# First product by thirds of the channels, lower weights on VectorE, one row sum moved in the first step

## The chip, the cores and the metric

The kernel runs on all eight cores of one Trainium2 chip. The metric is the device time of the slowest core in microseconds, the median of several executions. Each core works on its own images, and no core waits for another.

## The reference, cut to what matters

`x` is (16, 32, 32, 384). Two residual blocks follow each other. The part that the change touches is the beginning of the first one, for one image:

```python
x = x + _L0_conv_ref(_gn(x), w_pw1, star_scale, star_bias, w1, b1, w2, b2, w_pw2)
x = x + _L1_conv_ref(_gn(x), ...)

def _L0_conv_ref(x, w_pw1, star_scale, star_bias, w1, b1, w2, b2, w_pw2):
    h = jnp.einsum('bhwc,cm->bhwm', x, w_pw1)          # 384 -> 768 channels
    h = star_scale * jnp.maximum(h, 0.0) ** 2 + star_bias
    f = jnp.fft.rfft2(h, axes=(1, 2), norm='ortho')
    ...                                                # two layers per frequency, softshrink
    y = jnp.fft.irfft2(fc, s=(H, W), axes=(1, 2), norm='ortho') + h
    return jnp.einsum('bhwm,mc->bhwc', y, w_pw2)
```

`_gn` is a group norm without weights. `_L1_conv_ref` is a 1x1 convolution to 16 channels, a gated mixture of four 3x3 stencils at four scales, and a 1x1 convolution back.

## The kernel before, in words

Each core runs six images one after the other (`NI` = 6): four only as far as the gate of the second block needs them, two to the end. `b` counts them from 0. An image has 1024 positions in `NT` = 8 tiles of 128, 384 channels in `KC` = 3 thirds of 128, and 768 hidden channels in two halves of 384 (`HM`).

The order of the work is written out by hand for each engine, and semaphores join the engines. For one image it is this.

**Norm.** VectorE takes the statistics of x (`bn`, L1129), TensorE averages them over groups (`group_mean`, L561), GpSimd takes the root (`rstd`, L1514). VectorE then writes the normed third `k` in fp32 (`normed`, L1169, two instructions), ScalarE copies it to its upper part (`normed_hi`, L947), and VectorE subtracts to get the lower part (`normed_lo`, L1176, counts `xn_ready`).

**First product.** `pw1(b, n)`, n from 0 to 15, makes tile n mod 8 of half n div 8: for each third k three matmuls of 384 columns, upper by upper (L577), upper by lower weights (L578) and lower by upper (L579), nine in all, into one of two banks of PSUM (`front_bank[n % 2]`). ScalarE takes the relu out of the bank (L900, counts `relu_sb`), GpSimd squares it in place (`square`, L1483), and for each pair of tiles VectorE makes sum and difference (`fold_rows`, L1052 and L1054, counts `hid_ready`).

**Transform.** `transform` (L588, eight matmuls recorded) needs all four pairs of its half. It writes `col_bank`, which are banks 4 and 5; ScalarE copies one (`fold_copy`, L913) and VectorE adds and subtracts (`fold`, L1062 and L1064), which frees the banks for the next transform. There are twelve transforms: six beside the products n = 8 to 13, and six in the later steps, two in each of u = 1, 2, 3 (`group_of`). VectorE and GpSimd finish the folds (`finish_fold`, L462 to L466).

**Steps.** Then come nine steps u = 0 to 8 with the two small layers (`layer1_x` L608, `layer1_y` L618, `layer2_x` from L638, `layer2_y` L651), and the product with `w_pw2` (L672 to L674). In images 1 to 5 the end of the image before (inverse transform, residual and its statistics for the second norm) is woven in. There VectorE does in step 0, after the statistic 0 of the image before: statistic 1 (`bn_x1(b - 1, 1)`), the last row sum `fold_rows(b, 15)`, statistics 2 to 5 and the aggregate (L1143). The second transform of step 1 waits for the fold of the first.

**Start of the program.** SP issues, in this order: thirds 0 and 1 of x, the averaging table, third 2 of x, third 0 of `w_pw1`, the two numbers `star`, thirds 1 and 2 of `w_pw1`, then the tables, stencils and the other constants. ScalarE copies the upper part of the three thirds of `w_pw1` (counts `split_hi`). GpSimd takes the root first and then makes the three lower parts `w_pw1_lo` (L1549, counts `w_pw1_sb`). After product n = 2 TensorE spreads `star` over the partitions (L816) and multiplies the stencils (L752) into banks 4 and 5. VectorE takes them out in `setup`, after the first row sum: the star copy (L1310), four tap products (L1313), the tap sum (L1316), and the scaling of the transform's table (L1320, L1321). Only then may TensorE run the first transform (`setup_dve` at 4).

Of the kernel before, what the change touches and what calls it, by code (L numbers as in the profile page):

```python
# [8 lines left out]
ALU = mybir.AluOpType  # L9
# [167 lines left out]
def build(nc, x, w_pw1, star, mlp1_in, mlp2_in, w_pw2, c1w, c1b, clw, clb, c2, gate_w, gate_b, tables, stencils, out, at):  # L177
    with ExitStack() as ctx:
# [10 lines left out]
        tail_bank = bank[2:4] + bank[6:8]  # L189
        stencil_bank, conv2_bank = bank[4:6], bank[6:8] + bank[0:2]  # L190
# [116 lines left out]
        average_in, star_in, w_pw1_sb = sem("average_in"), sem("star_in"), sem("w_pw1_sb")  # L307
# [248 lines left out]
        def _(pe):  # L556
# [6 lines left out]
            def pw1(b, n):  # L563

                m, t = divmod(n, NT)
                if n < 2:
                    ge(pe, pw2_sb, NP2 * b)
                else:
                    pe.wait_ge(relu_sb, 2 * NT * b + n - 1)
                o, cols = front_bank[n % 2][:, 0:HM], slice(m * HM, (m + 1) * HM)  # L570
                for k in range(KC):
                    if n == 0:
                        pe.wait_ge(xn_ready, KC * b + k + 1)
                    if (b, n) == (0, 0):
                        pe.wait_ge(w_pw1_sb, k + 1)
# [4 lines left out]
                i.then_inc(pw1_ps, 1)  # L580

# [167 lines left out]
            def stencil_weights(experts):  # L749

                for e in experts:
                    i = mm(bank[5][0:SK, e * KK * R:(e + 1) * KK * R], stencil_sb[0:KK * R, e * SK:(e + 1) * SK],  # L752
# [55 lines left out]
            def iteration(b):  # L808
# [3 lines left out]
                for n in range(NT):  # L812
                    pw1(b, n)
                    if not tail and n == 2:
                        pe.wait_ge(star_in, 16)
                        mm(bank[4][:, 0:2], ones[0:1, :], star_sb, start=True, stop=True).then_inc(setup_pe, 1)  # L816
                        pe.wait_ge(stencils_in, 16 * 2)
                        stencil_weights(range(E))
                for t in range(NT) if tail else ():
                    back(b - 1, t)  # L820
                for n in range(NT, 2 * NT):
                    pw1(b, n)
                    if (b, n) == (0, NT):
                        pe.wait_ge(setup_dve, 4)
# [44 lines left out]
            group_mean(0, around, chain1, gv1_ps, small_bank)  # L869
            for b in range(NI):  # L870
# [172 lines left out]
        def _(dve):  # L1043
# [263 lines left out]
            def setup():  # L1307

                dve.wait_ge(setup_pe, 2)
                v.tensor_copy(small[:, 2:4], bank[4][:, 0:2]).then_inc(setup_dve, 1)  # L1310
                for e in range(E):
                    rows_out = bank[5][0:SK, e * KK * R:(e + 1) * KK * R].rearrange("p (d o) -> p d o", o=R)
# [5 lines left out]
                dve.wait_ge(setup_dve, 3)  # L1318
# [288 lines left out]
```

## Time and profile before

| | us |
|---|---|
| median of 3 runs | 867.19 (867.14 to 867.3) |
| the profiled execution | 867.7 |
| its span, slowest core (core 2) | 865.9 |
| spans of all cores | 860.3 to 865.9 |
| busy on core 2: TensorE | 795.8 (92% of the span) |
| VectorE | 593.7 (69%) |
| GpSimd | 388.8 (45%) |
| ScalarE | 317.1 (37%) |

The profile is of one execution on the slowest core; times in its views are microseconds from the start of the span. PE is TensorE, PEld its weight loads, DVE VectorE, ACT ScalarE, POOL GpSimd, SP the engine that issues the DMAs. A number in brackets behind a row is the time that the engine stood before the instruction, and what ended it.

### The profile page before, as it was taken

The page shows a single profiled execution, that of the slowest core. Times are in us where ns is not written, and L with a number is a line of the kernel's source. Part 1 is how long each engine was busy: PE and PEld are TensorE (multiplying, and loading weights), DVE is VectorE, ACT ScalarE, POOL GpSimd, SP SyncE. Part 2 cuts the span into 40 slices and gives each one's busy share as a digit, 9 for nine tenths or more (in the row PEclk, how much of TensorE's full clock was granted, in tenths as well). Part 3 has the DMA queues.
Part 4 walks back from the last instruction along what each step waited for, and adds up shares of the span by engine and source line. Part 5 has one row for each costly group of instructions (what it writes and reads, how often), then busy time and mean ns, then how long its engine had stood idle before and what let it go on. Part 6 is the DMA issues. An engine that isn't in the chain of part 4 may idle for free.

```text
span 865.9 us, 13789 instructions; the slowest of 8 cores (860.3 to 865.9 us)
## 1 busy us (share of the span) xinstructions
PE 795.8 (92%) x5114; PEld 688.0 (79%) x5114; DVE 593.7 (69%) x1439; ACT 317.1 (37%) x639; POOL 388.8 (45%) x554
## 2 busy tenths in 40 slices
PE   0899989999999999999999999999996999987986
PEld 0787659998779997779997779997786997765953
DVE  5667775467977377869377878388876377973364
ACT  2344441434452334432425443425430334442112
POOL 3347555146564246563346453346462246563000
PEclk9998998999999999999999999999997999988988
DMA  8502100200300201201102102003100200300003
GB/s 236 99 11 77 33 7 14 73 7 14 104 15 16 73 7 48 72 17 28 57 14 86 34 18 77 1 14 93 27 21 0 74 7 20 98 20 10 8 0 145
DMA packets 20150, 38.45 MB, mean 44 GB/s; under 512 B 8532, under 2 KB 9748, under 8 KB 19956
## 3 DMA queue, kind: packets, MB, share of 16 engines
q1 hardware_dynamic: 20084, 37.58, 15.4%
q8 instruction: 41, 0.67, 0.3%
q14 instruction: 25, 0.20, 0.1%
HBM read 24.39 MB, written 3.15 MB: 32 GB/s over the span
## 4 chain that ended last, share of the span: by engine, by line
PE 68%; DVE 20%; POOL 5%; ACT 3%; issue 2%; DMA 1%; SPq 0%; DVEq 0%; ACTq 0%; POOLq 0%
PE bank L588 6%; PE bank L608 6%; PE bank L577 6%; PE bank L578 6%; PE bank L579 5%; PE bank L672 4%; PE bank L618 4%; PE bank L673 4%; PE bank L674 4%; PE bank L721 4%; PE bank L651 4%; PE bank L745 3%; PE bank L638 2%; DVE stat L1129 2%; DVE xn_lo L1176 2%
## 5 line engine op out<-in xcount | busy, mean ns | idle before, releaser
L1483 POOL TENSOR_TENSOR hid<-hid 128x384 f32<-128x384 f32 x96 | 85.6, 892 | 205.2 <-ACT hid L900 205.2
L1498 POOL TENSOR_TENSOR mid_lo<-mid,mid_hi 128x288 fp32r<-128x288 f32 (+1 forms) x144 | 113.7, 794 | 130.4 <-ACT mid_hi L928 127.9
L672 PE MATMUL bank<-w_pw_hi,mix_hi 128*128 128x384 f32 x288 | 105.2, 365 | 18.6 <-POOL mix_lo L1505 10.1
L577 PE MATMUL bank<-w_pw_hi,xn_hi 128*128 128x384 f32 x288 | 102.3, 355 | 9.3 <-DVE xn_lo L1176 9.3
L1505 POOL TENSOR_TENSOR mix_lo<-mix_soft,mix_hi 128x512 fp32r<-128x512 f32 x72 | 90.1, 1288 | 42.6 <-ACT mix_hi L939 42.6
L673 PE MATMUL bank<-w_pw_lo,mix_hi 128*128 128x384 f32 x288 | 101.2, 351 | 0.0
L674 PE MATMUL bank<-w_pw_hi,mix_lo 128*128 128x384 f32 x288 | 101.2, 351 | 0.0
L608 PE MATMUL bank<-spec,w 96*128 96x288 f32 (+1 forms) x384 | 100.1, 404 | 0.0
L578 PE MATMUL bank<-w_pw_lo,xn_hi 128*128 128x384 f32 x288 | 97.6, 339 | 0.0
L579 PE MATMUL bank<-w_pw_hi,xn_lo 128*128 128x384 f32 x288 | 97.4, 338 | 0.0
L900 ACT ACTIVATE hid<-bank 128x384 f32<-128x384 f32 x96 | 47.1, 491 | 131.8 <-PE bank L579 131.8
L588 PEld LDWEIGHTS bank<-tab,hid 128*128 128x128 f32 x576 | 75.0, 192 | 22.0 <-issue 16.0
L588 PE MATMUL bank<-tab,hid 128*128 128x136 f32 x576 | 83.4, 288 | 9.6 <-DVE mix L1064 6.9
L1052 DVE TENSOR_TENSOR hid<-hid 128x384 f32<-128x384 f32 x48 | 28.1, 585 | 86.4 <-POOL hid L1483 86.4
L608 PEld LDWEIGHTS bank<-spec,w 96*128 96x128 f32 x384 | 70.6, 192 | 16.0 <-issue 4.2
L672 PEld LDWEIGHTS bank<-w_pw_hi,mix_hi 128*128 128x128 f32 x288 | 57.4, 199 | 25.5 <-issue 8.7
L926 ACT ACTIVATE mid<-bank,bias1x 128x288 f32<-128x288 f32 (+1 forms) x96 | 46.8, 488 | 81.9 <-PE bank L608 81.9
L1091 DVE SCALAR_TENSOR_TENSOR mix_soft<-bank,below_at,mix_soft 96x288 f32<-96x288 f32 (+1 forms) x144 | 71.6, 497 | 5.1
L1087 DVE SCALAR_TENSOR_TENSOR mix_soft<-bank,bias,spec 96x288 f32<-96x288 f32 (+1 forms) x144 | 70.4, 489 | 3.5 <-PE bank L651 3.4
L928 ACT ACTIVATE mid_hi<-mid 128x288 fp32r<-128x288 f32 (+1 forms) x144 | 62.1, 431 | 4.6
L577 PEld LDWEIGHTS bank<-w_pw_hi,xn_hi 128*128 128x128 f32 x288 | 54.9, 191 | 10.4 <-DVE xn_lo L1176 10.3
L638 PE MATMUL bank<-mid_hi,w2x_hi 128*96 128x288 f32 (+1 forms) x192 | 59.6, 310 | 3.5 <-POOL mid_lo L1498 2.0
(182 smaller groups left out, 1641.0 us busy)
## 6 DMA issues: line engine op xcount, KB each, us to landing
xin<-in_x SPq DMA_DIRECT2D x33, 512.0 KB, 5.1
spec<-spec SPq DMA_DIRECT2D x36, 136.0 KB, 2.3
mix_soft<-spec SPq DMA_DIRECT2D x36, 72.0 KB, 2.0
mix_soft<-spec SPq DMA_DIRECT2D x36, 64.0 KB, 2.0
x_last<-in_x SPq DMA_DIRECT2D x3, 512.0 KB, 5.0
out<-xin SPq DMA_DIRECT2D x6, 256.0 KB, 2.3
out<-x_last SPq DMA_DIRECT2D x6, 256.0 KB, 2.4
hid<-in_w_pw SPq DMA_DIRECT2D x3, 384.0 KB, 9.6
```

The lines of the kernel that those rows point to most:

```text
L577: mm(o, hi, w_pw1_hi[:, k, cols], start=(k == 0), stop=False)
L578: mm(o, hi, w_pw1_lo[:, k, cols], start=False, stop=False)
L579: i = mm(o, xn_lo[:, k, t], w_pw1_hi[:, k, cols], start=False, stop=(k == KC - 1))
L588: i = mm(col_bank[t // 2][:, t % 2 * 2 * NFOLD:(t % 2 + 1) * 2 * NFOLD], hid_m[m][:, 2 * t + 1 - parity, j * P:(j + 1) * P], fold_table_sb ...
L608: t = mm(o, w1_of[r][:, kb, 0:P], spec[:, slot(kb), r, lo:hi], start=(r == 0), stop=(r == 1))
L638: mm(o, w2x_hi[:, kb, cols], upper, start=True, stop=False)
L672: mm(o, hi, w_pw2_hi[:, k, :], start=(k == 0), stop=False)
L673: mm(o, hi, w_pw2_lo[:, k, :], start=False, stop=False)
L674: t = mm(o, lo, w_pw2_hi[:, k, :], start=False, stop=(k == 2 * HT - 1))
L1483: g.tensor_tensor(r, r, r, ALU.mult).then_inc(square_sb, 1)
L1498: g.tensor_tensor(mid_lo[at_], mid[at_], mid_hi[u // 4][at_], ALU.subtract).then_inc(mid_lo_sb, 1)
L1505: g.tensor_tensor(kept_of(mix_lo[tile], half), kept_of(mix_soft[tile], half), kept_of(mix_hi[:, tile], half), ALU.subtract).then_inc(mix_s ...
```

## The change

It has four parts.

1. For image 0 the first half of the product is summed third by third (`pw1_by_thirds`): for k = 0, 1, 2, for all eight tiles, three matmuls each, into eight banks of PSUM. The eight tiles are complete only in the last third. The relu of these tiles reads `bank[n]`. Products n = 8 to 15 go on in two banks as before.
2. The lower weights: third 0 on GpSimd ahead of the root, thirds 1 and 2 on VectorE, between the norms (`w_pw1_rest`). The norms go third by third.
3. `star` is loaded ahead of the last third of x and spread right behind the group means. `setup` becomes `star_out`, `scaled_tables` (behind the last lower part of x) and `stencils_out`. The stencils are multiplied behind product n = 8, now in bank 6; VectorE takes them out behind the last row sum of the first half and ahead of the first fold.
4. In step 0 of images 1 to 5 the last row sum stands ahead of statistic 1.

```diff
@@ PSUM @@
+        setup_bank = bank[6]
@@ SP @@
                 if k == 1:
                     sp.dma_start(table("average"), ...
+                    sp.dma_start(star_sb, star).then_inc(star_in, 16)
             for k in range(KC):
                 sp.dma_start(w_pw1_in[:, k], w_pw1[:, k]).then_inc(w_pw1_loaded[k], 16)
-                if k == 0:
-                    sp.dma_start(star_sb, star).then_inc(star_in, 16)
@@ TensorE @@
                 if n < 2:
                     ge(pe, pw2_sb, NP2 * b)
+                elif (b, n // 2) == (0, NT // 2):
+                    pe.wait_ge(relu_sb, n - NT + 1)
                 else:
                     pe.wait_ge(relu_sb, 2 * NT * b + n - 1)
...
+            def pw1_by_thirds():
+                for k in range(KC):
+                    pe.wait_ge(xn_ready, k + 1)
+                    if k == 0:
+                        pe.wait_ge(w_pw1_sb, 1)
+                    else:
+                        pe.wait_ge(w_pw1_rest_sb, k)
+                    for t in range(NT):
+                        if (k, t) == (0, 5):
+                            pe.wait_ge(setup_dve, 2)
+                        o, hi = bank[t][:, 0:HM], xn_hi[:, k, t * P:(t + 1) * P]
+                        mm(o, hi, w_pw1_hi[:, k, 0:HM], start=(k == 0), stop=False)
+                        mm(o, hi, w_pw1_lo[:, k, 0:HM], start=False, stop=False)
+                        i = mm(o, xn_lo[:, k, t], w_pw1_hi[:, k, 0:HM], start=False, stop=(k == KC - 1))
+                        if k == KC - 1:
+                            i.then_inc(pw1_ps, 1)
...
-                for n in range(NT):
+                if not tail:
+                    pw1_by_thirds()
+                for n in range(NT) if tail else ():
                     pw1(b, n)
-                    if not tail and n == 2:
-                        pe.wait_ge(star_in, 16)
-                        mm(bank[4][:, 0:2], ones[0:1, :], star_sb, start=True, stop=True).then_inc(setup_pe, 1)
-                        pe.wait_ge(stencils_in, 16 * 2)
-                        stencil_weights(range(E))
...
                     pw1(b, n)
                     if (b, n) == (0, NT):
-                        pe.wait_ge(setup_dve, 4)
+                        pe.wait_ge(stencils_in, 16 * 2)
+                        pe.wait_ge(relu_sb, 7)
+                        stencil_weights(range(E))
+                        pe.wait_ge(setup_dve, 3)
...
             group_mean(0, around, chain1, gv1_ps, small_bank)
+            pe.wait_ge(star_in, 16)
+            mm(bank[5][:, 0:2], ones[0:1, :], star_sb, start=True, stop=True).then_inc(setup_pe, 1)
@@ ScalarE @@
-                fn(hid_m[m][:, t, :], front_bank[n % 2][:, 0:HM], ACT.Relu).then_inc(relu_sb, 1)
+                source = bank[n] if b == 0 and n < NT else front_bank[n % 2]
+                fn(hid_m[m][:, t, :], source[:, 0:HM], ACT.Relu).then_inc(relu_sb, 1)
@@ VectorE @@
                 for n in range(1, NT - 1, 2):
                     fold_rows(b, n)
-                    if not tail and n == 1:
-                        setup()
...
                 for n in range(NT, 2 * NT):
+                    if (b, n) == (0, NT):
+                        stencils_out()
                     for tile, parity in groups_beside(n):
...
                         if u == 0:
+                            fold_rows(b, 2 * NT - 1)
                             bn_x1(b - 1, 1)
-                            fold_rows(b, 2 * NT - 1)
                             for n in range(2, 2 * KC):
                                 bn_x1(b - 1, n)
...
+            def w_pw1_rest(k):
+                dve.wait_ge(split_hi, k + 1)
+                v.tensor_tensor(w_pw1_lo[:, k, :], w_pw1_in[:, k, :], w_pw1_hi[:, k, :], ALU.subtract).then_inc(w_pw1_rest_sb, 1)
...
+            star_out()
             normed(0, 0)
+            w_pw1_rest(1)
+            normed_lo(0, 0)
             normed(0, 1)
-            normed_lo(0, 0)
+            w_pw1_rest(2)
+            normed_lo(0, 1)
             normed(0, 2)
-            normed_lo(0, 1)
             normed_lo(0, 2)
+            scaled_tables()
@@ GpSimd @@
+            pool.wait_ge(split_hi, 1)
+            g.tensor_tensor(w_pw1_lo[:, 0, :], w_pw1_in[:, 0, :], w_pw1_hi[:, 0, :], ALU.subtract).then_inc(w_pw1_sb, 1)
             rstd(0, var1, rstd1)
-            for k in range(KC):
-                pool.wait_ge(split_hi, k + 1)
-                g.tensor_tensor(w_pw1_lo[:, k, :], w_pw1_in[:, k, :], w_pw1_hi[:, k, :], ALU.subtract).then_inc(w_pw1_sb, 1)
```

## Rows read from the trace of the kernel before

**Rows 1.** The spans of the cores, with the mean granted clock of TensorE.
```profile
core 1: 861.8 us, clock 0.976
core 2: 865.9 us, clock 0.968
```

**Rows 2.** Timeline of core 2, 11 to 24 us: start, us, engine, line, what [idle, releaser].
```profile
11.72 0.84 ACT L1023 ACTIVATE w_pw_hi<-hid 128x768 fp32r<-128x768 f32 x1 [9.70 <-DMA hid<-in_w_pw]
...
15.28 5.69 POOL L1549 TENSOR_TENSOR w_pw_lo<-hid,w_pw_hi 128x768 fp32r<-128x768 f32 x3
15.34 3.95 DVE L1169 TENSOR_SCALAR mid<-xin,gst 128x512 f32<-128x512 f32 x2 [0.74 <-POOL gst L1514]
...
19.33 1.06 ACT L947 ACTIVATE xn_hi<-mid 128x1024 fp32r<-128x1024 f32 x1 [4.38 <-DVE mid L1169]
21.62 1.21 DVE L1176 TENSOR_TENSOR xn_lo<-mid,xn_hi 128x1024 fp32r<-128x1024 f32 x1
...
22.87 1.00 DVE L1169 TENSOR_SCALAR mid<-xin,gst 128x512 f32<-128x512 f32 x2
...
22.89 0.69 PE L577 MATMUL bank<-w_pw_hi,xn_hi 128*128 128x384 f32 x1 [8.49 <-DVE xn_lo L1176]
```

**Rows 3.** Timeline of core 2, TensorE's matmuls, 25 to 30 us.
```profile
25.06 0.69 PE L577 MATMUL bank<-w_pw_hi,xn_hi 128*128 128x384 f32 x1 [0.84 <-DVE xn_lo L1176]
...
29.01 0.36 PE L579 MATMUL bank<-w_pw_hi,xn_lo 128*128 128x384 f32 x1
```

**Rows 4.** Timeline of core 2, 32 to 45.5 us.
```profile
32.68 1.34 DVE L1313 TENSOR_TENSOR mix<-bank,mix 96x240 f32<-96x240 f32 x4
...
34.05 1.25 DVE L1316 TENSOR_REDUCE stw<-mix 96x320 f32<-96x960 f32 x1
...
39.03 0.49 ACT L900 ACTIVATE hid<-bank 128x384 f32<-128x384 f32 x1 [1.07 <-PE bank L579]
...
39.60 1.14 POOL L1483 TENSOR_TENSOR hid<-hid 128x384 f32<-128x384 f32 x1 [0.73 <-ACT hid L900]
...
40.59 0.49 ACT L900 ACTIVATE hid<-bank 128x384 f32<-128x384 f32 x1 [1.07 <-PE bank L579]
...
42.02 0.56 DVE L1052 TENSOR_TENSOR hid<-hid 128x384 f32<-128x384 f32 x1 [1.97 <-POOL hid L1483]
...
43.32 1.16 PE L588 MATMUL bank<-tab,hid 128*128 128x136 f32 x8 [1.20 <-DVE hid L1054]
...
44.95 0.44 DVE L1062 TENSOR_TENSOR mix<-bank,mix 128x272 f32<-128x272 f32 x1 [1.78 <-ACT mix L913]
```

**Rows 5.** Timeline of core 2, GpSimd at 64 us, two squares back to back.
```profile
63.95 1.61 POOL L1483 TENSOR_TENSOR hid<-hid 128x384 f32<-128x384 f32 x2 [4.90 <-ACT hid L900]
```

**Rows 6.** Windows of core 2 around 384 us: busy us by engine, then granted clock.
```profile
380.00:384.00 4.00, 2.69 (x20) 1.83 (x19) 3.33 (x8) 0.64 (x2) 4.00 (x4) 1.00 0.00 0
384.00:388.00 4.00, 4.00 (x17) 3.96 (x16) 0.51 (x1) 0.00 (x0) 3.31 (x3) 0.57 0.24 55
```

**Rows 7.** Timeline of core 1, VectorE, the aggregates of images 2 and 3.
```profile
331.96 0.35 DVE L1143 BATCH_NORM_AGGREGATE mv<-stat 128x2 f32<-128x12 f32 x3
...
457.70 0.35 DVE L1143 BATCH_NORM_AGGREGATE mv<-stat 128x2 f32<-128x12 f32 x3
```

**Rows 8.** Timeline of core 2, VectorE, the same two instructions.
```profile
334.84 0.35 DVE L1143 BATCH_NORM_AGGREGATE mv<-stat 128x2 f32<-128x12 f32 x3
...
462.18 0.35 DVE L1143 BATCH_NORM_AGGREGATE mv<-stat 128x2 f32<-128x12 f32 x3
```

**Rows 9.** Timeline of core 2, 202 to 212 us, the first step of image 1.
```profile
202.62 1.28 DVE L1129 BATCH_NORM_STATS2 stat<-xin 128x6 f32<-128x512 f32 x2
...
205.08 0.81 DVE L1052 TENSOR_TENSOR hid<-hid 128x384 f32<-128x384 f32 x1 [1.18 <-POOL hid L1483]
...
206.57 2.46 DVE L1129 BATCH_NORM_STATS2 stat<-xin 128x6 f32<-128x512 f32 x4
...
210.34 1.17 PE L588 MATMUL bank<-tab,hid 128*128 128x136 f32 x8 [0.72 <-DVE mix L1064]
```

More of the change, by code:

```diff
@@ L304, in build @@
         gate_diag = gate_tmp[0:NGATE, 80:80 + OWN * E].rearrange("p (e j) -> p e j", e=E)
-        average_in, star_in, w_pw1_sb = sem("average_in"), sem("star_in"), sem("w_pw1_sb")
+        average_in, star_in, w_pw1_sb, w_pw1_rest_sb = sem("average_in"), sem("star_in"), sem("w_pw1_sb"), sem("w_pw1_rest_sb")
         tables_in, stencils_in, w_pw1_loaded, const_in = (
@@ L573, in pw1 @@
                         pe.wait_ge(xn_ready, KC * b + k + 1)
-                    if (b, n) == (0, 0):
-                        pe.wait_ge(w_pw1_sb, k + 1)
                     hi = xn_hi[:, k, t * P:(t + 1) * P]
@@ L751, in stencil_weights @@
                 for e in experts:
-                    i = mm(bank[5][0:SK, e * KK * R:(e + 1) * KK * R], stencil_sb[0:KK * R, e * SK:(e + 1) * SK],
+                    i = mm(setup_bank[0:SK, e * KK * R:(e + 1) * KK * R], stencil_sb[0:KK * R, e * SK:(e + 1) * SK],
                            clw_sb[:, :, :].rearrange("p d o -> p (d o)"), start=True, stop=True)
@@ L1305, in bias_carried, with star_out, scaled_tables, stencils_out @@
                 v.tensor_copy(twice_bias[:, first], small_bank[:, 0:C]).then_inc(bias2_step, 1)
-            def setup():
+            def star_out():
+                dve.wait_ge(setup_pe, 1)
+                v.tensor_copy(small[:, 2:4], bank[5][:, 0:2]).then_inc(setup_dve, 1)
+            def scaled_tables():
+                dve.wait_ge(setup_dve, 2)
+                dve.wait_ge(tables_in, 16)
+                v.tensor_scalar(dc, star_bias, float(np.sqrt(H * W)), None, ALU.mult)
+                v.tensor_scalar(fold_table_sb, fold_table_sb, star_scale, None, ALU.mult).then_inc(setup_dve, 1)
+            def stencils_out():
                 dve.wait_ge(setup_pe, 2)
-                v.tensor_copy(small[:, 2:4], bank[4][:, 0:2]).then_inc(setup_dve, 1)
                 for e in range(E):
-                    rows_out = bank[5][0:SK, e * KK * R:(e + 1) * KK * R].rearrange("p (d o) -> p d o", o=R)
+                    rows_out = setup_bank[0:SK, e * KK * R:(e + 1) * KK * R].rearrange("p (d o) -> p d o", o=R)
                     v.tensor_tensor(taps_out[:, e], rows_out.unsqueeze(1).to_broadcast([SK, NV, KK, R]),
@@ L1317, in setup @@
                                 AX.X, ALU.add).then_inc(setup_dve, 1)
-                dve.wait_ge(setup_dve, 3)
-                dve.wait_ge(tables_in, 16)
-                v.tensor_scalar(fold_table_sb, fold_table_sb, star_scale, None, ALU.mult)
-                v.tensor_scalar(dc, star_bias, float(np.sqrt(H * W)), None, ALU.mult).then_inc(setup_dve, 1)
             def iteration(b):
```

## The prediction

> **What bounds the kernel now.** First the cores: the slowest, core 2, has a span of 865.9 us at a mean granted clock of 0.968, core 1 one of 861.8 at 0.976 [rows 1]. The page's slices show TensorE busy nearly throughout, so I asked where TensorE still stands and whether the change touches that. Its list of waits names VectorE first, and in the timeline two such places lie near the change.
>
> The first is the start. TensorE does no product until 22.89, because VectorE's first two norms run slowly: 3.95 us for the first pair while GpSimd splits the weights (5.69 us for three), against 1.00 for a later pair with GpSimd idle [rows 2]. The first product then runs at 1.2 GHz: from 25.06, without a longer gap, the twelfth matmul starts at 29.01 [rows 3], 0.33 each when the few short gaps are taken out. Later it runs at 2.4 GHz, nine matmuls per 1.56 us (the distance of two relus), 0.173 each [rows 4]. The first transform starts at 43.32, when the last row sum of the first half is out: relu 40.59, square, sum from 42.02, transform [rows 4].
>
> The second place comes once in each of images 1 to 5 and is what the small fourth part of the change moves. VectorE takes two statistics at 202.62, then stands 1.18 us for GpSimd's last square, sums from 205.08, takes four more statistics from 206.57 (2.46 us, 0.615 each), aggregates, and folds; TensorE's second transform of that step starts at 210.34 after standing 0.72 us for that fold [rows 9]. The same lines come back five times, the waits alike to 0.01 us.
>
> **The change, part by part.** The sum is made against the profiled execution, 867.7 us with a span of 865.9; the median of the runs is 867.19, 0.5 below it.
>
> Start, VectorE. The norms' first instruction stays at 15.34: the upper copy of the first weights starts at 11.72 and takes 0.84 [rows 2], GpSimd's lower part of them at most 1.90 (5.69 by three), to 14.5. The root that GpSimd takes next ends at 15.3 and is short beside that, so I count no delay; on a core where the weights land late it could be some tenths. The star load, now ahead of the last third of x on SP's queue, can cost nothing (the queue is full of x by then) or one issue, some 0.5; I take 0. Star product and copy lie under the root. Then, with GpSimd idle: a norm 1.00, to 16.34; the ScalarE copy of 1.06, to 17.5, and under it a lower weight on VectorE at 0.91 (three quarters of the 1.21 that 1024 columns take), so nothing; the lower part of the norm 1.21, to 18.7 [rows 2]. The next thirds come by the same steps 3.4 us apart, at 22.1 and 25.5. The scaling of the table (1.1) comes behind them, when nobody needs it.
>
> Start, TensorE. From 18.74, 24 matmuls per third. In the trace the slow clock lasted 3.9 us from 25.06: so 12 slow matmuls, then fast ones. The first third ends at 24.8, the second at 28.9, the last at 33.1, so each third of x is there in time. Product 8 follows to 34.7, the stencil products (some 0.9) to 35.6; their new wait for seven relus is over by then (29.6 + 6 x 0.52 + 0.49 = 33.2), and only transforms queue behind it. All this is seven microseconds ahead of before, but the transform waits for row sums of all eight tiles, and these used to be spread over the product. Now all eight banks end within 4.2 us.
>
> Start, GpSimd: what is late next. First relu 29.6, first square 0.57 later [rows 4], 30.2. Squares run at 0.81 back to back (two in 1.61 [rows 5]), but one that met a row sum took 1.14 [rows 4], and the sum that met GpSimd took 0.81 instead of 0.56 [rows 9]. Three free squares and five that meet a sum make 2.4 + 5.7, to 38.3. One operation of the pair before is then still due (0.6), and the last pair runs against square 8 (two operations at 0.81, 1.6): **transform at 40.5, 2.8 us earlier**. The bounds: no square slowed and the pair at its old 1.3 gives 38.0, a gain of 5.3; the clock up only after 6.1 us (from the very first product at 22.89 to 29.0, half of the extra 2.2 lost) and each of five squares held for the whole 0.56 of a sum gives 42.8, a gain of 0.5.
>
> A meeting costs the square 0.33 by the rows, 1.14 against half of 1.61, and my term keeps to that; the full holding is rival (e). By the Trainium skill, SBUF — State Buffer, section "SBUF: two separate sides", a VectorE operation with two SBUF inputs and a GpSimd operation exclude each other for the whole instruction, and by it the sum would be (e)'s.
>
> Behind the transform. The tap sums now stand on VectorE between the last row sum and the first fold: 1.34 + 1.25 = 2.6 us [rows 4]. The fold used to start 1.63 behind the transform's start, so it comes 1.0 later and TensorE's second transform with it. They were free before: VectorE did them where nobody waited. But TensorE has by then stood from 35.6 to 40.5, and I expect the granted clock to fall. From 380 to 384 it was busy for 2.69 of 4 us, and the four behind have a granted clock of 0.57, 1.2 GHz for most of them [rows 6]; 4.9 us of standing is much more. What one such stretch costs is seen against core 1: the same aggregate stands at 331.96 on core 1 and 334.84 on core 2, and one image later at 457.70 and 462.18 [rows 7, 8]. The lag grows from 2.88 to 4.48, so 1.6 us. With a slow transform the fold is late anyway, and the tap sums hide. One stretch costs 1.6, two in a row 3.2, none leaves the 1.0: **I take 1.9**.
>
> The moved row sum. Its operation cannot begin before 205.08, since GpSimd's square ends then. The second statistic, which used to fill the 1.18 us of waiting, now runs behind it. Five statistics instead of four stand between sum and fold: fold and transform come 0.615 later, five times, **+3.1 us**. Bounds: the wait before the fold is an engine's real wait in each image, so 0 only where later slack takes it back, and no more than 0.68, two statistics in 1.28 with the start of one. I take 0.615 in full: the five lines show no engine idle in front of the fold but TensorE.
>
> Sum: -2.8 + 1.9 + 3.1 = +2.2. That is 869.9 for a profiled execution and **869.4** against the median.
>
> **The rivals.** (a) Squares and sums flow better and the clock stays up: the transform at 38.9, the tap sums' 1.0 in place of 1.9, so -4.4 + 1.0 + 3.1 = -0.3, 866.9. For it: a square with no sum beside it takes 0.81. Against it: the squares before had pauses in which the sums could run, and now they have none. (b) The other side: the moved statistic costs nothing, since ScalarE or GpSimd paces the step behind it; -2.8 + 1.9 = -0.9, 866.3. It decides if TensorE's wait of 0.72 in front of the second transform of that step does not grow. Against it: the wait exists, ends with VectorE's fold, and VectorE has no idle time between 205.08 and it. (c) The low clock stretches of the slowest core fall elsewhere, since everything behind the start moves by some microseconds. Cores 1 and 2 differ by 4.1 us, and one stretch is worth 1.6. One or two fewer give 869.4 - 1.6 to 3.2, some 867.0, or with the best of the start below 865. (d) The same to the worse: two stretches in a row behind the long idle time, or one more where TensorE's wait grows from 0.72 to 1.33: 869.4 + 1.6 = 871.0. (e) A square that meets a sum is held for all of its 0.56: five by 0.23 more, 869.4 + 1.2 = 870.6. For it: VectorE's own sums do grow when they meet GpSimd, 0.81 for 0.56; against it the 1.14.
>
> **How the numbers follow.** Forecast 0.40, (a) 0.12, (b) 0.09, (c) 0.17, (d) 0.12, (e) 0.10. A measurement of this kernel can tell 0.2%, 1.73 us, from no change: 865.46 to 868.92. The forecast, 869.4 with its own 868.0 to 870.6, lies beyond for 0.25 and within for 0.15; (a) is within for 0.08 and faster for 0.04; (b) 0.05 and 0.04; (c) 0.08 and 0.09; (d) and (e) are slower but for 0.02. Slower 0.45, same 0.38, faster 0.17. The range leaves out a tenth on each side: 865.2, where (c) meets a good start, to 871.8, (d) with the late transform.
>
> **What would show it.** In the new trace: matmuls from about 18.7; relus of the first eight tiles 0.52 apart from 29.6; squares without a gap and above 0.81; the first transform near 40.5 with a wait on VectorE's row sum, clock 0.5 behind it; in images 1 to 5 no idle time filled before the last row sum, 1.8 us of standing instead of 1.18, and TensorE's wait at the second transform at 1.33. I am wrong in the start if the transform stands before 39, and in the fourth part if the wait stays at 0.7 or a later wait shrinks by as much.

## The result, and the profile after

The changed kernel takes **865.78 us** against 867.38 for the one before (medians of 20 runs each), a ratio of 0.9978 with an interval of 0.9971 to 0.9985: a small gain, 0.22% or 1.9 us, but clear of no change. The medians, here and in the table of experiments, are over all runs, while the ratios and the means over cores leave out the slow runs, in which cores of one die or of both showed a lower granted clock and the time was some per cent longer (three of these twenty). Measured again (below, the last experiment) the ratio was 0.9974 [0.9963, 0.9985]. The forecast was 869.4, slower; the measured time lies in its range of 865.2 to 871.8, but at the end that the forecast gave to rival (c). So nearly every direct step has to be compared with its place in the new trace, and then what the sum had left out.

The cores of the changed kernel, as in [rows 1]: span from the first to the last instruction, and mean granted TensorE clock.

```profile
core 0: 862.3 us, clock 0.980
core 1: 862.7 us, clock 0.976
core 2: 858.9 us, clock 0.982
...
core 6: 861.3 us, clock 0.976
core 7: 861.2 us, clock 0.980
```

Core 1 is the slowest now, 862.7 against 865.9. Look at the second column too: six of eight cores are at 0.980 or above, where before none was above 0.977 and the two of [rows 1] stood at 0.976 and 0.968. Since the lower of the clock's two levels (1.2 GHz) is half of the upper (2.4 GHz), a core's time at it is twice (1 - mean clock) by the span: 2 x 0.032 x 865.9 = 55 us on core 2 before, 41 us on core 1 after.

The start in the timeline of core 1 (start, duration, engine, line, operation, idle time with its releaser), as in [rows 2]:

```profile
11.81 1.81 POOL L1583 TENSOR_TENSOR w_pw_lo<-hid,w_pw_hi 128x768 fp32r<-128x768 f32 x1 [10.97 <-ACT w_pw_hi L1044]
11.98 1.66 DVE L1175 SCALAR_TENSOR_TENSOR gst<-gst,mv 128x3 f32<-128x3 f32 x1
...
14.56 0.55 POOL L1550 TENSOR_TENSOR gst<-gst,small 128x1 f32<-128x1 f32 x1 [0.94 <-DVE gst L1179]
15.15 1.00 DVE L1190 TENSOR_SCALAR mid<-xin,gst 128x512 f32<-128x512 f32 x2 [0.15 <-POOL gst L1550]
16.07 0.95 DVE L1458 TENSOR_TENSOR w_pw_lo<-hid,w_pw_hi 128x768 fp32r<-128x768 f32 x1
17.28 1.23 DVE L1197 TENSOR_TENSOR xn_lo<-mid,xn_hi 128x1024 fp32r<-128x1024 f32 x1 [0.26 <-ACT xn_hi L968]
...
18.56 0.69 PE L594 MATMUL bank<-w_pw_hi,xn_hi 128*128 128x384 f32 x1 [3.76 <-DVE xn_lo L1197]
```

The norms are free, 1.00 for two as forecast. But the second row shows something that the forecast lacks: an operation of 128x3 elements took 1.66 us, because GpSimd's lower weight (1.81) runs beside it; before it took 0.16. It stands in the chain to the first norm.

From the first squares to the second transform, as in [rows 4]:

```profile
29.62 4.13 ACT L921 ACTIVATE hid<-bank 128x384 f32<-128x384 f32 x8 [5.84 <-PE bank L596]
30.19 8.99 POOL L1519 TENSOR_TENSOR hid<-hid 128x384 f32<-128x384 f32 x9 [15.07 <-ACT hid L921]
31.84 1.17 DVE L1073 TENSOR_TENSOR hid<-hid 128x384 f32<-128x384 f32 x1 [6.04 <-POOL hid L1519]
33.04 1.06 DVE L1075 SCALAR_TENSOR_TENSOR hid<-hid 128x384 f32<-128x384 f32 x1
...
39.63 0.56 DVE L1075 SCALAR_TENSOR_TENSOR hid<-hid 128x384 f32<-128x384 f32 x1
40.11 1.34 DVE L1344 TENSOR_TENSOR mix<-bank,mix 96x240 f32<-96x240 f32 x4
40.34 2.15 PE L606 MATMUL bank<-tab,hid 128*128 128x136 f32 x8 [4.75 <-DVE hid L1075]
41.49 1.23 DVE L1347 TENSOR_REDUCE stw<-mix 96x320 f32<-96x960 f32 x1
...
44.31 1.09 PE L606 MATMUL bank<-tab,hid 128*128 128x136 f32 x8
```

Relus 0.52 apart from 29.62, nine squares without a gap, the sums beside them at 1.17 and 1.06, TensorE standing 4.75 us, and then a transform of 2.15 us where one at the full clock takes 1.16 [rows 4].

The first step of image 1, as in [rows 9]:

```profile
200.40 0.81 DVE L1073 TENSOR_TENSOR hid<-hid 128x384 f32<-128x384 f32 x1 [1.77 <-POOL hid L1519]
201.24 0.71 DVE L1075 SCALAR_TENSOR_TENSOR hid<-hid 128x384 f32<-128x384 f32 x1
201.88 3.05 DVE L1150 BATCH_NORM_STATS2 stat<-xin 128x6 f32<-128x512 f32 x5
...
206.24 1.17 PE L606 MATMUL bank<-tab,hid 128*128 128x136 f32 x8 [1.31 <-DVE mix L1085]
```

VectorE stands 1.77 in place of 1.18, five statistics follow in place of four, and TensorE stands 1.31 in place of 0.72. TensorE's waits for VectorE's fold add up to 11.1 us in the list of waits (first row: the changed kernel; 6.9 before). The second fence is the kernel without its fourth part, experiment 2. Each is of the kernel's slowest core, and gives the sum, the number of waits and the longest:

```profile
PE bank L606 <- DVE mix L1085: 11.1, 13, 1.3
```

```profile
PE bank L606 <- DVE mix L1085: 8.1, 13, 1.3
```

That is 3.0 us of waiting between these two, as forecast. And the kernel is faster all the same. Where did it go?

**How far each kernel has come.** The aggregates of the statistics are the same instructions in every kernel, once or twice per image. Measured from each core's own first one (which depends on when x arrives, 10 to 12 us) and averaged over the eight cores of one profiled execution:

| us from the first aggregate to | first transform | second transform | 2nd aggregate | 3rd | 5th | 9th | end |
|---|---|---|---|---|---|---|---|
| before | 31.68 | 34.38 | 132.27 | 196.06 | 321.81 | 574.48 | 851.71 |
| changed | 30.22 | 34.49 | 131.04 | 195.42 | 322.02 | 574.69 | 850.00 |
| changed without part 4 | 30.15 | 34.44 | 130.99 | 194.80 | 320.80 | 572.29 | 850.11 |
| before with part 4 | | | 132.45 | 196.84 | 323.18 | 575.90 | 851.11 |

Read the third row against the second: the fourth part costs 0.62 at the third aggregate, 1.22 at the fifth, 2.40 at the ninth, as forecast (0.615 per image); and at the end it costs nothing. From the ninth aggregate to the end the changed kernel needs 275.3 us, the one without part 4 277.8, the one before 277.2. The windows of that stretch, core 0 of the kernel without part 4 and core 5 of the changed kernel (busy us of PE, PEld, DVE, ACT and POOL with instructions, then granted clock, DMA share, GB/s):

```profile
core 0: us, PE busy (x) PEld busy (x) DVE busy (x) ACT busy (x) POOL busy (x), PEclk, DMA share, GB/s
...
600.00:858.00 258.00, 232.16 (x1416) 191.63 (x1416) 168.46 (x416) 84.01 (x170) 93.57 (x125) 0.93 0.11 33
```

```profile
600.00:858.00 258.00, 229.80 (x1432) 189.60 (x1430) 171.22 (x423) 85.39 (x173) 94.84 (x130) 0.96 0.13 37
```

More matmuls (1432 for 1416) in less busy time (229.8 for 232.2): the clock is higher. Over all cores this stretch has 0.93 or 0.94 on seven cores of eight without part 4, and 0.95 or 0.96 on seven of eight in the changed kernel. Added up from the trace's records of the granted clock, a core spends 25.4 us from the ninth aggregate to the end at the low level in the changed kernel, 36.2 without part 4 and 34.9 in the kernel before.

That the clock, and not some slack of the engines, gives the delay back can be seen inside one execution. Of the kernel without part 4, seven cores have 35 to 39 us at the low level behind the ninth aggregate and need 278.2 to 278.6 us for the stretch; the eighth, core 1, has 23.4 and needs 274.1. Of the changed kernel, seven cores have 23 to 27 us and need 274.4 to 275.4; the eighth, again core 1, has 34.3 and needs 278.4. So at about equal low time the two kernels need nearly the same, and part 4 changes how many cores are of which kind. The low stretches stand at the same places in both, at about 650, 770, 788 and 834 us and at the very end. They last 10.2, 6.8, 6.8 and 6.8 us on five cores of the kernel before (10.2, 3.4, 6.8 and 3.4 on the others), and 6.8, 3.4, 3.4 and 3.4 on six of the changed kernel.

### The profile page after: what moved, and what is told of

Read it like the earlier page. It is cut to its first block, busy times and chain, and to the rows that moved or that the text cites. A ratio compares the mean times of both kernels' runs of the same rounds, so it can differ in the third digit from the quotient of the medians.

```text
span 862.7 us, 13790 instructions; the slowest of 8 cores (858.9 to 862.7 us)
## 1 busy us (share of the span) xinstructions
PE 789.8 (92%) x5114; PEld 683.4 (79%) x5114; DVE 595.8 (69%) x1441; ACT 316.9 (37%) x639; POOL 384.6 (45%) x552
## 4 chain that ended last, share of the span: by engine, by line
PE 68%; DVE 20%; POOL 5%; ACT 3%; issue 2%; DMA 1%; SPq 0%; DVEq 0%; ACTq 0%
PE bank L606 6%; PE bank L626 6%; PE bank L577 5%; PE bank L579 5%; PE bank L578 5%; PE bank L636 4%; PE bank L690 4%; PE bank L739 4%; PE bank L669 4%; PE bank L691 4%; PE bank L692 4%; PE bank L763 3%; DVE stat L1150 3%; PE bank L656 3%; POOL mix_lo L1541 2%
## 5 line engine op out<-in xcount | busy, mean ns | idle before, releaser
L690 PE MATMUL bank<-w_pw_hi,mix_hi 128*128 128x384 f32 x288 | 103.7, 360 | 19.2 <-POOL mix_lo L1541 10.6
L606 PE MATMUL bank<-tab,hid 128*128 128x136 f32 x576 | 83.0, 287 | 17.2 <-DVE mix L1085 11.1
L577 PE MATMUL bank<-w_pw_hi,xn_hi 128*128 128x384 f32 x264 | 93.0, 352 | 0.0
L1073 DVE TENSOR_TENSOR hid<-hid 128x384 f32<-128x384 f32 x48 | 30.6, 637 | 87.4 <-POOL hid L1519 87.4
L578 PE MATMUL bank<-w_pw_lo,xn_hi 128*128 128x384 f32 x264 | 88.8, 336 | 0.0
L579 PE MATMUL bank<-w_pw_hi,xn_lo 128*128 128x384 f32 x264 | 88.8, 336 | 0.0
L947 ACT ACTIVATE mid<-bank,bias1x 128x288 f32<-128x288 f32 (+1 forms) x96 | 46.8, 488 | 80.2 <-PE bank L626 80.2
L960 ACT ACTIVATE mix_hi<-mix_soft 128x512 fp32r<-128x512 f32 x72 | 40.0, 618 | 49.3 <-DVE mix_soft L1126 48.2
```

Source lines behind the costliest of these rows:

```text
L577: mm(o, hi, w_pw1_hi[:, k, cols], start=(k == 0), stop=False)
L578: mm(o, hi, w_pw1_lo[:, k, cols], start=False, stop=False)
L579: i = mm(o, xn_lo[:, k, t], w_pw1_hi[:, k, cols], start=False, stop=(k == KC - 1))
L606: i = mm(col_bank[t // 2][:, t % 2 * 2 * NFOLD:(t % 2 + 1) * 2 * NFOLD], hid_m[m][:, 2 * t + 1 - parity, j * P:(j + 1) * P], fold_table_sb ...
L690: mm(o, hi, w_pw2_hi[:, k, :], start=(k == 0), stop=False)
```

## The experiments

Twelve experiments in three groups, the last two of them repeats; those of a group ran on one chip and share its runs of the kernel before. Low time is (1 - clock) x 2 x span, the mean over all cores and the same runs as for the ratio. Taken within each kernel and pooled over a group, a core's span grows by 0.27 to 0.30 us per us of low time. The last column takes each kernel's mean span to the same low time of 40 us with that slope, and so gives an estimate of its **direct cost** with the clock set aside. Kernel by kernel the slope is 0.21 to 0.34, lowest (0.21 to 0.23) in experiments 1 and 9 to 12; with each kernel's own slope the column moves by at most 0.3 us. In the second group all four profiles also show stretches at a clock of 0.81, which those of the other groups do not, so low time is only compared inside a group.

| group, kernel | ratio to before | median us | mean of the cores | low time | mean at 40 us low |
|---|---|---|---|---|---|
| 1 before | 1 | 868.21 | 862.45 | 44.0 | 861.31 |
| 1 sum alone | 0.9985 [0.9975, 0.9995] | 867.15 | 862.48 | 36.9 | 863.37 |
| 1 sum back | 0.9962 [0.9948, 0.9976] | 865.19 | 861.47 | 45.2 | 860.00 |
| 1 filled start | 0.9982 [0.9973, 0.9992] | 866.56 | 862.12 | 36.5 | 863.10 |
| 1 filled step 0 | 0.9961 [0.9947, 0.9974] | 864.72 | 859.95 | 34.0 | 861.65 |
| 2 before | 1 | 868.08 | 862.73 | 48.4 | 860.23 |
| 2 odd squares | 0.9976 [0.996, 0.9992] | 866.08 | 860.76 | 46.7 | 858.78 |
| 2 delay | 1.002 [1.0008, 1.0032] | 869.83 | 865.24 | 48.1 | 862.84 |
| 2 back, filled | 0.9975 [0.9952, 0.9997] | 866.82 | 861.82 | 46.8 | 859.78 |
| 2 weights alone | 1.0013 [0.9998, 1.0028] | 869.13 | 862.69 | 45.0 | 861.22 |
| 3 before | 1 | 867.64 | 862.33 | 43.7 | 861.33 |
| 3 five delays | 0.9991 [0.9981, 1.0001] | 866.61 | 862.85 | 36.2 | 863.88 |
| 3 sixth statistic | 0.9997 [0.9986, 1.0008] | 866.54 | 862.60 | 37.6 | 863.24 |
| 3 sum again | 0.9989 [0.9979, 0.9998] | 866.53 | 862.55 | 37.6 | 863.20 |
| 3 changed again | 0.9974 [0.9963, 0.9985] | 865.39 | 861.42 | 36.3 | 862.41 |

The first questions were which part carries the time.

**1. The moved row sum alone.**

```
                         if u == 0:
+                            fold_rows(b, 2 * NT - 1)
                             bn_x1(b - 1, 1)
-                            fold_rows(b, 2 * NT - 1)
```

> The kernel before with the fourth part alone: in step 0 of images 1 to 5 the last row sum ahead of statistic 1. Theory A (my term for this part was right, and the time that I missed came from low clock stretches of TensorE): TensorE's wait in front of the second transform of step 1 grows from 0.72 to 1.3 us in each of five images, and the kernel becomes slower by about 3.0 us, ratio 1.0035. Theory B (the moved sum costs nothing in the end, since something behind it takes the delay back, or it gives back a low clock stretch): ratio 1.000 or below.

At equal low time it costs 2.1 us (863.37 - 861.31), and TensorE's waits for the fold rise from 6.9 to 9.9. The kernel is not slower: its cores spend 7 us less at the low clock. The wait is as forecast, the direct price somewhat below its 3.1, and the outcome is theory B's.

**2. The changed kernel without it.** The same two lines the other way round, in the changed kernel.

> The changed kernel with the fourth part undone, so parts 1 to 3 alone. Theory A: 3.0 us faster than the changed kernel, so near 862.8 us, ratio to the kernel before 0.9945; wait in front of the second transform back at 0.72. Theory B: as the changed kernel, 865.8, ratio 0.998.

The start alone makes 0.9962, between the two theories (5 runs behind the ratio). Its cores have as much low time as before (45.2), and are 1.3 us shorter at equal low time. Adding the moved sum to it (the changed kernel, group 3) costs 2.4 us at equal low time and leaves a ratio of 0.9974. So part 4 brings nothing on top of the start; it is only far cheaper than its 3 us.

**3. TensorE kept busy in the long wait before the first transform** (24 useless matmuls behind the stencil products, results thrown away).

```
+            def fill(count):
+                for _ in range(count):
+                    mm(bank[2][:, 0:HM], w_pw1_hi[:, 0, 0:P], w_pw1_hi[:, 0, 0:HM], start=True, stop=True)
                         stencil_weights(range(E))
+                        fill(24)
```

> The changed kernel with 24 matmuls of no use behind the stencil products, some 4.1 us of TensorE in the time in which it waits for the last row sum (35.6 to 40.3); their result is not read. Theory A: the first transform stays near 40.3, the granted clock stays at 1.00 behind it, so a core saves 1.6 us (one low stretch) or 3.2 (two) less the 1.0 that the tap sums then cost: 0.6 to 2.2 us faster than the changed kernel, 864.5, ratio 0.9965. Theory B (the low stretches behind the start do not matter for the end): ratio 0.998 as the changed kernel.

In its timeline (core 2) the filler ends just before the transform, which then takes 1.17 instead of 2.15:

```profile
37.39 4.44 PE L770 MATMUL bank<-w_pw_hi 128*128 128x384 f32 x24
42.21 1.17 PE L606 MATMUL bank<-tab,hid 128*128 128x136 f32 x8 [0.39 <-DVE hid L1081]
...
45.58 1.17 PE L606 MATMUL bank<-tab,hid 128*128 128x136 f32 x8 [0.63 <-DVE mix L1091]
```

From the first to the second transform: 2.70 us in the kernel before, 3.35 with the filler, 4.27 in the changed kernel (means of eight cores). So the tap sums cost 0.65 where the clock is up, and the low clock another 0.92. But the gain did not last: the second aggregate comes only 0.3 us earlier than in the changed kernel, and the ratio is 0.9982, that of theory B. On three cores the clock falls in the step behind it instead, at about 66 us; in the changed kernel it does so on one.

**4. The kernel before with that step filled** (6 and 7 useless matmuls in step 0 of image 0, before and behind `layer1_y`).

```
+                        if (b, u) == (0, 0):
+                            fill(6)
                         layer1_y(b, u)
+                        if (b, u) == (0, 0):
+                            fill(7)
```

> The kernel before with 13 matmuls of no use in step 0 of image 0 (six ahead of the third product of layer 1, seven behind it), where TensorE waits for ScalarE and for the last row sum, 63.7 to 67.2; their result is not read. Theory A (the low clock stretch at 66 to 73, which six of eight cores have before and one of eight after, is where part of the missing time lies): the granted clock stays at 1.00 from 64 to 74 on all cores, and the cores that had it, the slowest among them, end 1.0 to 1.5 us earlier: 866.1, ratio 0.9985. Theory B: no change, or slower by the up to 0.5 us that the fillers may be in the way, ratio 1.000 to 1.0006.

Windows (columns as in the last fences of windows) of core 0 here, whose clock stays up, and of core 2 in the kernel before:

```profile
64.00:68.00 4.00, 4.00 (x26) 2.90 (x25) 2.22 (x7) 2.96 (x7) 3.94 (x7) 1.00 0.92 296
68.00:72.00 4.00, 2.68 (x17) 2.15 (x16) 3.40 (x5) 2.12 (x5) 4.00 (x4) 1.00 0.07 15
```

```profile
64.00:68.00 4.00, 1.99 (x11) 1.29 (x12) 2.34 (x7) 2.81 (x7) 4.00 (x8) 0.82 0.87 247
68.00:72.00 4.00, 4.00 (x14) 3.46 (x13) 3.26 (x4) 1.24 (x3) 4.00 (x3) 0.50 0.41 132
```

Thirteen matmuls that do nothing make the kernel 3.4 us faster, 0.9961, with no change to its work. Low time falls by 10 us, to 34.0. At equal low time nothing is gained (861.65 for 861.31). So low time alone can move this kernel by as much as the forecast's whole sum of 2.2 us (2.5 in the mean of the cores). And most of it is not saved where the filler stands: in the profiled executions low time falls from 46.9 to 29.0 us, and 10.6 of these 17.9 us lie behind the ninth aggregate (24.3 for 34.9).

**5. Odd squares of the first half on VectorE** (to the kernel of experiment 2).

```
                 if first and n % 2:
                     return
...                                                # the other squares: counted by two
+                if b == 0 and n < NT:
+                    dve.wait_ge(relu_sb, n + 1)
+                    v.tensor_tensor(lower, lower, lower, ALU.mult).then_inc(odd_sb, 1)
```

> As e2_sum_back (the changed kernel without its fourth part), and in image 0 the squares of tiles 1, 3, 5 and 7 of the first half are made by VectorE, just ahead of their row sum, those of tiles 0, 2, 4 and 6 by GpSimd. If GpSimd's nine squares without a pause, slowed by the row sums, set the first transform (my term for the start), it comes 2 to 3 us earlier than in e2_sum_back, near 37.8 against 40.3, and the kernel gains as much: 1.5 to 2.5 us below e2_sum_back, ratio 0.994. Rival: VectorE becomes the bound there (square and two sums for each of four pairs, each beside GpSimd), the transform moves by less than 1 us.

No gain: 0.9976 against 0.9962 for the kernel that it is built on, each to its own runs of before. The first transform comes 0.4 us earlier (29.77 for 30.14 from the first aggregate, mean of the cores), the second aggregate 0.5 (130.49 for 130.99). VectorE now does a square and two sums per pair back to back, and the first transform (40.50 on the slowest core) waits for it as before: this is the rival of the expectation, GpSimd handed the bound over.

**6. One delay of 2.4 us** (14 useless matmuls in step 1 of image 1 of the kernel before).

```
+                    if (b, u) == (1, 1):
+                        fill(14)
```

> The kernel before with 14 matmuls of no use (2.4 us at the full clock) at one place on TensorE's path, in step 1 of image 1; their result is not read. Nothing else is changed. Theory C (formed after e1_sum_alone: a delay of work behind the low clock stretch at 128 us shifts the later places where TensorE stands against the moments at which the clock is set, so that fewer or shorter low stretches follow): mean low clock time of a core falls from 44 us by several us, and the kernel is less than 2.4 us slower, perhaps not slower at all: ratio 0.9985 to 1.001. Rival (the moved row sum has an effect of its own on VectorE or GpSimd that saves time, and the delay as such saves nothing): low clock time stays at 44 us, ratio 1.0028.

It costs what it is long: 1.002, and at equal low time 2.6 us. The low time does not change (48.1 for 48.4), though the low time of this group holds stretches at 0.81. So it isn't enough that what lies behind comes later.

**7. The filler of experiment 4 in the kernel of experiment 2.**

> As e2_sum_back, with the 13 matmuls of no use of e4_filled_step0 in step 0 of image 0; their result is not read. If the gains of the start (e2_sum_back, 0.9962) and of the filled step (e4_filled_step0, 0.9961) were both terms of their own, the ratio would be 0.992. If both come mostly from how the low clock stretches fall, the filler has little left to save, as e2_sum_back has a low stretch at 66 us on one core of eight only: 0.996, as e2_sum_back.

0.9975 with a wide interval, low time 46.8 for 48.4: the two gains do not add. The low stretch at 66 us stood on one core of eight in experiment 2, so the filler finds nearly nothing left there. And the larger part of experiment 4's fall, the one behind the ninth aggregate, is missing: 34.0 us there for 24.3, of which 4.2 us are from stretches at 0.81. Why it is missing is not shown.

**8. The weights on VectorE alone** (in the kernel before: first lower weight on GpSimd ahead of the root, the other two between VectorE's norms; the product in its old order).

> The kernel before with the second part alone: lower weights of thirds 1 and 2 on VectorE between the norms, third 0 on GpSimd ahead of the root, the norms third by third; the product tile by tile as before. The first third is ready at 18.7, but the first tile needs all three, and the last is ready at 25.5 instead of 26.2. So the first transform comes 0.7 to 1 us earlier (42.5), and the kernel is 0.7 us faster at equal low clock time, ratio 0.999. If the gain at the start came from the weights and not from the thirds, it would be 2.8 us, ratio 0.9965.

No gain, 1.0013. The first matmul comes some 3 us earlier, yet the first transform comes 1.0 us later (32.72 us behind the first aggregate for 31.68, mean of the cores). The first tile waits for all three thirds, and its last third starts 14.64 us behind the first aggregate, against 14.44 before. Then the slow clock lasts longer: 17 matmuls of the product at it for 12 (means of the cores). So the weights alone are not the start's gain; it needs the thirds over eight banks, the moved setup, or both, and these two were not run apart.

The open question was then why part 4 lowers the low time. With it every image from the second on falls 0.6 us further behind; but it also makes TensorE stand longer in one place, and changes an order.

**9. The same lateness with TensorE busy** (four useless matmuls, 0.69 us, in step 1 of images 1 to 5 of the kernel before).

```
+                    if tail and u == 1:
+                        fill(4)
                     layer1_y(b, u)
```

> Kernel before with four useless matmuls (0.69 us at 2.4 GHz) ahead of layer1_y in step 1 of images 1 to 5: TensorE is as late there as the moved row sum makes it, but busy instead of standing, and no order on VectorE is changed. Theory D (the moved row sum lowers the cores' low clock time only because everything behind it comes some 0.6 us later in each image): the low clock time falls by about 8 us against the kernel before of this call, and the ratio lies between 0.998 and 1.0005 like that of the sum alone. Theory S (it falls because of the standing or the new order itself): the low clock time stays within 3 us, and the ratio is 1.0020 to 1.0040, five times 0.5 to 0.7 us.

Low time 36.2 for 43.7, ratio 0.9991, 2.55 us dearer at equal low time. TensorE works more here and stands no longer, so longer standing isn't needed.

**10. The same lateness and the same standing with the old order** (a sixth statistic, its result thrown away).

```
                             fold_rows(b, 2 * NT - 1)
+                            v.bn_stats(spare[:, :], x_of(b - 1)[:, 0, by_half(0)])
                             for n in range(2, 2 * KC):
```

> Kernel before with one useless statistic (0.615 us) on VectorE behind the last row sum of step 0 in images 1 to 5, its result thrown away: the last four stay behind it, so TensorE's wait before the second transform of step 1 grows from 0.7 to 1.3 us as with the moved row sum, but the row sum keeps its place. Theory S (longer standing there lowers the low clock time elsewhere): low clock time about 8 us less than before, ratio 0.998 to 1.0005. Theory D gives the same here. If it stays within 3 us of before and the ratio is 1.0030 to 1.0040, neither holds, and the fall lies in the moved row sum's own order.

In the timeline of its core 2 the useless statistic stands behind the sum, and TensorE's wait is the 1.31 of the changed kernel:

```profile
204.71 0.68 DVE L1367 BATCH_NORM_STATS2 spare<-xin 128x6 f32<-128x512 f32 x1
...
205.31 2.45 DVE L1130 BATCH_NORM_STATS2 stat<-xin 128x6 f32<-128x512 f32 x4
...
209.07 1.17 PE L589 MATMUL bank<-tab,hid 128*128 128x136 f32 x8 [1.31 <-DVE mix L1065]
```

Low time 37.6, ratio 0.9997. A useless instruction five times over, 1.9 us dearer at equal low time, and the kernel isn't slower.

**11. The moved sum alone, again.**

> The kernel before with the moved row sum alone, again, on the chip of these runs. If the fall of the low clock time belongs to the kernel, it is 5 us or more below the kernel before of this call, and the ratio again 0.9975 to 0.9995. If the fall belonged to the chip or the hour of the first runs, the low clock time is within 3 us of before and the ratio is 1.002 to 1.0035, the direct cost.

0.9989 and 37.6 us. The fall of the low time belongs to the kernel, not to the chip of the first group.

**12. The changed kernel, again.**

> The changed kernel itself, on the chip of these runs. If what was measured belongs to the kernel: ratio 0.997 to 0.999 and low clock time 5 us or more below before. If the low clock time is a matter of the chip or the hour: within 3 us of before, and the ratio near 1.001, the direct sum of -1.1 and +2.5 us.

0.9974 and 36.3 us; 1.1 us dearer than the kernel before at equal low time, and 2.2 us faster in fact.

Experiment 9 has neither the longer standing nor the new order, experiment 10 not the new order, and all three have the lateness and agree within 1.4 us of low time: **a little lateness in every image is enough**, without the standing and without the order. In the profiled executions most of their gain in low time lies behind the ninth aggregate: 27.9, 29.0 and 28.1 us there for 34.9. They need 276.3, 275.2 and 275.1 us for that stretch, the kernel before 277.2.

## Why the prediction was wrong

Point by point, by its own steps.

**Start, VectorE and TensorE: right in form, too large.** Norms of 1.00, then the lower weight and the lower norm, came in the order and length said. The first product at 18.56 and the transform at 40.34 look like the forecast's 18.7 and 40.5, but core 1 had its first aggregate at 10.23, and the core of [rows 2] had it at 11.85. Measured from there over all cores the transform gained 31.68 - 30.22 = **1.5 us, not 2.8**. Of the missing 1.3, 1.2 stand between aggregate and first norm, 3.50 us on every core before and 4.68 on average after. On six cores one of the small VectorE operations was stretched to between 1.1 and 1.7 us (on core 1 the 1.66 for 0.16). On cores 2 and 6, where the weights landed late, none was, and the root, behind the lower weight on GpSimd, began 0.8 to 0.9 us later instead. The forecast had counted that second case as some tenths, and had not looked at the small VectorE operations beside GpSimd's lower weight at all. By the Trainium skill, SBUF — State Buffer, section "SBUF: two separate sides", a VectorE operation with two SBUF inputs and a GpSimd operation that reads SBUF keep each other out for the whole instruction. The trace agrees for this one: begun at 11.98, it ended at 13.64, just behind GpSimd's operation (11.81 to 13.62).

**Squares: right.** Nine in 8.99 us from 30.19 against a forecast of eight by 38.3. Rival (e), full holding, is out here: two squares alone are 1.61 and two sums 1.12, together 2.7 if they excluded each other; the pairs follow each other 2.2 apart (first sums at 34.03, 36.23 and 38.43 on core 1). So the exclusion for the whole instruction, which the prediction takes from the Trainium skill beside (e), does not show in these pairs; the measurement decides.

**Behind the transform: about right.** +1.9 forecast, and from the first to the second transform 4.27 - 2.70 = +1.6. The clock fell on all eight cores (0.59 on core 1 from 40 to 44), and experiment 3 splits it into 0.65 for the tap sums (forecast 1.0) and 0.9 for the clock (forecast 1.6 for a stretch, part of which is then shared with the tap sums). Over all runs a stretch of 3.4 us costs 0.9 to 1.0 at the end, by the 0.27 to 0.30 per us above, and not the 1.6 that two aggregates of two cores had suggested.

**The two together** were to give -0.9 and give +0.1 at the second transform. At the second aggregate it is -1.2. What lies between is the low stretch at about 66 us that six cores had before and one core has after: rival (c)'s mechanism, not the forecast's.

**The moved row sum: the step that failed.** The forecast had +3.1 at the end. Its wait grew by 0.6 five times, TensorE's list of waits by 3.0, and it costs 2.40 us at the ninth aggregate. The sum then took for granted that a delay that no later slack takes back stays in the time, and named as slack only an engine's waiting. What took it back is TensorE's clock in the last 280 us. With part 4 a core has 11 us less at the low level there (25.4 for 36.2), and needs 2.5 us less for the stretch. Measured net of part 4: +0.0 us in the mean of the cores when done alone (862.48 for 862.45), +0.2 in group 3.

**Rival (c)** had this place and this size, low stretches falling elsewhere and times near 867.0 or below 865, and had 0.17. It was thought of as the luck of the slowest core. The runs show it as a property of the kernel that repeats on another chip (experiments 1 and 11). So the forecast had the mechanism among its rivals, but not as a consequence of the change. Rival (b), the moved statistic costs nothing, gives 866.3, the nearest number of all, but its test failed: the wait did grow to 1.3.

**The slowest core** is a second part. The time is that of the slowest of eight, and before three cores (2, 5 and 6) had 55 us of low time where the others had 40 to 43, with spans of 865.3 to 865.9. In the runs the slowest core lay 2.9 us above the mean of the cores before, 1.4 after (group 3). In the 17 runs behind the first ratio it was 1.9. So -0.9 us in the mean became -2.2 in the time. Either part goes with this: 3.1 became 1.6 in experiment 2, the start alone, and 1.8 in experiment 1, part 4 alone. In the second group it is less clear (3.6 before, 2.7 to 2.9 in the two kernels built on the new start).

**What stays open.** Why the last 280 us are so sensitive. It isn't simply how late they begin: relative to the kernel before, the ninth aggregate comes 2.2 us earlier in experiment 2 (low time behind it 36.2), 1.7 earlier in 4 (24.3), 0.2 later in the changed kernel (25.4), 1.2 to 1.8 later in 9 to 11 (27.9 to 29.0), and 4.3 later in 6 (34.5, 2.9 of it at 0.81). Long and short alternate. That the distances between the places where TensorE stands decide it is likely, as the stretches of a core hang together, but only argued. Nothing here would let one compute it ahead.

Two versions have a lower ratio than the changed kernel: its start without the fourth part (0.9962 [0.9948, 0.9976]), and the kernel before with thirteen useless matmuls (0.9961 [0.9947, 0.9974]). The intervals overlap with those of the changed kernel. In the mean of the cores the first gains 1.0 us, no more than the changed kernel's 0.9, and the second 2.5.

## What to carry to other kernels

Where a kernel has short stands of TensorE in every period, keep two sums: the direct one, and the time at the low clock, read core by core from the granted clock. A change of half a microsecond per period can move the second by more than the first, in either direction, so such a forecast needs a range on both sides of no change and the better part of its chance there. To judge the edit itself, compare the distance between the same two instructions, from the same starting instruction, over all cores; a time on the slowest core's page, like 40.34 for 40.5, can agree by accident. And when work goes back to GpSimd at the start, look at every small VectorE operation beside it, and at what GpSimd itself does next, not only at the large ones.

## What the runs showed of the hardware

- An operation of 128x3 elements on VectorE took 1.66 us beside a GpSimd operation of 1.81 us, ten times its 0.16.
- Pooled over a group, a core's span grew by 0.27 to 0.30 us per us at the low clock (0.21 to 0.34 kernel by kernel), where a span that hung on TensorE alone would grow by 0.5.
- Thirteen useless matmuls in one step took 10 us of low time and 3.4 us of time away.
- Two cores of one execution that ran the same kernel needed 274.1 and 278.2 us for the same last part, with 23 and 35 us of it at the low clock.
- After the stand before the first transform (4.75 us on every core) the granted clock was at 0.5 for 3.4 us on three cores and for 6.8 on five, in the same kernel and the same run.
